# A state-space block with its skip term on GpSimd, a stacked product for the decay sums, and two split strips moved

**Profile.** The page is one execution under the profiler, slowest core; times in us unless marked ns, Lnnn a source line. Parts: engine busy times, 40 slices in busy tenths (PEclk is TensorE's granted clock), DMA queues, the critical chain, the costliest instruction groups (busy, mean ns, idle before and its releaser), DMA issues.

```text
span 1112.7 us, 18849 instructions
## 1 busy us (share of the span) xinstructions
PE 1037.0 (93%) x5566; PEld 562.1 (51%) x5566; DVE 630.1 (57%) x1509; ACT 519.5 (47%) x786; POOL 245.6 (22%) x360
## 2 busy tenths in 40 slices
PE   4799999999978999999999999789999999999977
PEld 1244444444435555656565555545555555655534
DVE  5778787885447677676767766623233332323333
ACT  4666666665436465464637444314233242433423
POOL 0422122221112342525253432400100101000010
PEclk9899999999989999999999999989999999999989
DMA  9999999997897759494957748163745547375200
GB/s 373 416 418 406 383 397 398 388 391 302 343 351 288 268 186 332 156 364 152 354 182 270 267 167 286 55 216 134 247 136 195 193 155 237 119 230 161 75 9 10
DMA packets 75698, 278.46 MB, mean 250 GB/s; under 512 B 8464, under 2 KB 8464, under 8 KB 75280
## 3 DMA queue, kind: packets, MB, share of 16 engines
q1 hardware_dynamic: 74304, 270.57, 65.6%
q10 hardware_dynamic: 720, 5.38, 1.2%
q0 software_dynamic: 640, 2.10, 0.5%
HBM read 208.80 MB, written 69.21 MB: 250 GB/s over the span
## 4 chain that ended last, share of the span: by engine, by line
PE 58%; issue 5%; DVE 4%; ACT 2%; DMA 1%; POOL 1%; DVEq 0%; ACTq 0%; POOLq 0%; SPq 0%
PE b_ps L382 30%; PE acc_ps L382 24%; DVE union L1234 2%; PE tr_ps L382 1%; DMA ring<-adj_dram 1%; PE b_ps L582 1%; DVE halves L319 1%; PE b_ps L535 1%; PE b_ps L536 1%; ACT wide L974 0%; PE b_ps L610 0%; ACT z_t L877 0%; PE tr_ps L405 0%; PE tr_ps L617 0%; DVE x L1364 0%
## 5 line engine op out<-in xcount | busy, mean ns | idle before, releaser
L382 PE MATMUL acc_ps<-ring,feat 128*128 128x512 f16 x768 | 183.4, 382 | 6.7 <-DVE feat L1187 5.9
L319 DVE TENSOR_TENSOR halves<-ring,halves 128x1024 f16<-128x1024 f32 x128 | 152.3, 1219 | 58.8 <-ACT halves L311 58.4
L1364 DVE SCALAR_TENSOR_TENSOR x<-b_ps,gate,x 128x128 f32 (+1 forms) x256 | 72.1, 344 | 157.4 <-PE b_ps L382 157.4
L311 ACT ACTIVATE halves<-ring 128x1024 f16<-128x1024 f32 x128 | 130.6, 1049 | 59.1 <-DMA ring<-adj_dram 39.4
L382 PEld LDWEIGHTS acc_ps<-ring,feat 128*128 128x128 f16 x768 | 75.2, 99 | 93.6 <-issue 18.8
L382 PE MATMUL acc_ps<-halves,feat 128*128 128x512 f16 x384 | 92.8, 393 | 23.5 <-DVE halves L319 15.6
L382 PE MATMUL acc_ps<-halves,sup 128*128 128x512 f16 x384 | 93.3, 391 | 17.6 <-DVE halves L319 14.8
L382 PE MATMUL b_ps<-wide,par 128*128 128x512 f32 x192 | 101.2, 609 | 4.1 <-ACT wide L974 2.0
L319 DVE TENSOR_TENSOR union<-ring,union 128x1024 f16<-128x1024 f32 x64 | 87.2, 1381 | 28.8 <-ACT union L311 28.7
L382 PEld LDWEIGHTS b_ps<-par,wide 128*128 128x128 f32 x640 | 79.9, 191 | 34.9 <-issue 18.9
L974 ACT ACTIVATE wide<-b_ps,bn_f,bn_s 128x512 f32<-128x512 f32 x64 | 49.0, 777 | 90.2 <-PE b_ps L382 90.2
(11 more groups left out here) (188 smaller groups left out, 1517.9 us busy)
## 6 DMA issues: line engine op xcount, KB each, us to landing
ring<-adj_dram SPq DMA_DIRECT2D x192, 512.0 KB, 7.0
ring<-saved_halves SPq DMA_DIRECT2D x192, 512.0 KB, 4.6
saved_halves<-halves SPq DMA_DIRECT2D x88, 512.0 KB, 6.9
saved_halves<-union SPq DMA_DIRECT2D x40, 512.0 KB, 6.2
side<-x_dram SPq DMA_DIRECT2D x4, 512.0 KB, 6.4
out_dram<-x POOLq DMA_DIRECT2D x8, 256.0 KB, 3.8
x<-x_dram ACTq DMA_DIRECT2D x1, 1792.0 KB, 15.4
par<-par_dram ACTq DMA_DIRECT2D x1, 1666.5 KB, 10.3
```

What stands on the lines that cost most here:

```text
L311: nc.scalar.activation(buffer(ph, q)[:, 0], ring[:, q % SLOTS], ACT.Copy).then_inc(hi_done, 1)
L319: dve.tensor_tensor(buffer(ph, q)[:, 1], ring[:, q % SLOTS], buffer(ph, q)[:, 0], ALU.subtract).then_inc(lo_done, 1)
L382: return nc.tensor.matmul(o, l, r, start=start, stop=stop, **k)
L1364: V.scalar_tensor_tensor(out=x[:, t0 + c, :], in0=b7[:, c * D:(c + 1) * D], scalar=gate[:, c, e:e + 1], in1=x[:, t0 + c, :], op0=ALU.mult, ...
```

**Timings so far.**

| | before |
|---|---|
| median of 3 runs | 1115.27 us (1115.2 to 1115.35) |
| profiled execution | 1114.31 us, span 1112.7 us |
| TensorE busy | 1037.0 us, 93% |
| VectorE busy | 630.1 us, 57% |
| ScalarE busy | 519.5 us, 47% |
| GpSimd busy | 245.6 us, 22% |
| mean granted TensorE clock | 0.98 |

**Reference program.**

```python
A_cum = jnp.cumsum(dA, axis=-1)
Lmat = jnp.exp(segsum(dA))                 # exp(A_cum[l] - A_cum[s]) for l >= s, else 0
xdt = xh * dtc[..., None]
Y_diag = jnp.einsum('bcln,bcsn,bhcls,bcshp->bclhp', Cc, Bc, Lmat, xdt)
...
Y_off = jnp.einsum('bcln,bchpn,bhcl->bclhp', Cc, prevs, jnp.exp(A_cum))
Y = (Y_diag + Y_off + xh * D[:, None]).reshape(Bsz, L, D_INNER)
Y = Y * jax.nn.silu(z)
Y = Y * jax.lax.rsqrt(jnp.mean(Y * Y, axis=-1, keepdims=True) + EPS) * norm_w
```

**Modification.** In the second pass:

- The skip term is no longer a product with a diagonal matrix on TensorE. GpSimd multiplies the transposed xh by D (`xd`), adds VectorE's sum (`ya`), then multiplies by silu(z) as before: three GpSimd operations per chunk where there was one.
- The decay sums were one product for the columns and four for the rows, beside the mask. Both parts are now one bf16 product per chunk of a stacked left and right matrix; VectorE builds four left and four right matrices per block, eight operations of 96 x 128.
- The split strips are 0 to 3, 6, 7, 12 and 13; before they were 0 to 3, 6, 7, 11 and 12. AHEAD goes from 4 to 3, and the stores of the split strips are placed accordingly.
- The product with the state comes first in its accumulation group, not last.

```diff
-KINDS = ["V" * 16, "VVVVHHVVHHHVVHHH", "H" * 16]
-AHEAD = 4
-KEEP = (4, 5, 8, 9)
+KINDS = ["V" * 16, "VVVVHHVVHHHHVVHH", "H" * 16]
+AHEAD = 3
+KEEP = (4, 5, 8)
...
-                wait(pe, p1["rows"], 3 * a + 3)
-                hc = slice(c * NH, (c + 1) * NH)
                 mm(b5[:].rearrange("p (h l) -> p h l", h=NH), ident16[:], barred[:].unsqueeze(1).broadcast_to([P, NH, P]),
                    stop=False, skip_group_check=True)
-                mm(b5[:].rearrange("p (h l) -> p h l", h=NH), rows[:], unpick[:, hc].unsqueeze(2).broadcast_to([P, NH, P]),
-                   start=False, stop=False, skip_group_check=True)
-                for h in range(NH):
-                    ins = mm(b5[:, h * P:(h + 1) * P], pick[:, c * NH + h:c * NH + h + 1].broadcast_to([P, P]), rows[:],
-                             start=False, stop=(h == NH - 1), skip_group_check=True)
-                ins.then_inc(p1["rb_ps"], 1)
+                wait(pe, p1["right"], 4 * a + 4)
+                wait(pe, p1["left"], 4 * a + c + 1)
+                mm(b5[:], left[:, c, :], right.rearrange("p h l -> p (h l)"), start=False, skip_group_check=True).then_inc(p1["rb_ps"], 1)
...
                 wait(pe, p1["zs"], 2 * a + 2)
-                for k in range(2):
-                    mm(b6[:, k * P:(k + 1) * P], xs[k][:, cc], skip_d[:, k, :], start=k == 0, stop=False,
-                       skip_group_check=True)
+                mm(b6[:, DI:2 * DI], cs[:, cc], state[i][:], start=True, stop=False, skip_group_check=True)
                 wait(pe, p1["m"], n + 1)
                 wait(pe, p1["xdt"], n + 1)
                 for h in range(NH):
-                    mm(b6[:, h * HD:(h + 1) * HD], decay[i][:, h, :], xdt[i][:, h * HD:(h + 1) * HD],
-                       start=False, stop=False, skip_group_check=True)
-                mm(b6[:, DI:2 * DI], cs[:, cc], state[i][:], start=False, stop=True, skip_group_check=True).then_inc(p1["y_ps"], 1)
+                    ins = mm(b6[:, h * HD:(h + 1) * HD], decay[i][:, h, :], xdt[i][:, h * HD:(h + 1) * HD],
+                             start=False, stop=h == NH - 1, skip_group_check=True)
+                ins.then_inc(p1["y_ps"], 1)
...
                         wait(act, p1["st_ps"], n - 1)
+                        wait(act, p1["xd"], n - 1)
                         A(xt[i][:], b4[:, 0:DI + DS], ACT.Copy).then_inc(p1["xT"], 1)
...
                 else:
-                    lo(AHEAD, 7)
+                    lo(AHEAD, 6)
                 norm_apply(n, lambda c: x[:, t0 + c, :], lambda c: xhat[:, c, :])
-                lo(2 if first else 7, 8)
+                lo(2 if first else 6, 8)
...
+                wait(dve, p1["rows"], 3 * a + 3)
+                for h in range(NH):
+                    V.tensor_scalar(right[:, h], rows[:], picks[:, 2, h:h + 1], picks[:, 4, h:h + 1], ALU.mult, ALU.add).then_inc(p1["right"], 1)
+                for c in range(C):
+                    V.tensor_scalar(left[:, c], rows[:], picks[:, 0, c:c + 1], picks[:, 1, c:c + 1], ALU.mult, ALU.add).then_inc(p1["left"], 1)
                 lo(8, G)
...
+                        wait(pool, p1["yT_ps"], n - 1)
+                        wait(pool, p1["ssq"], n - 1)
+                        Q.tensor_tensor(y2[i][:], xt[i][:, 0:DI], skip_d[:].rearrange("p k d -> p (k d)"), ALU.mult).then_inc(p1["xd"], 1)
                     if 1 <= step <= C:
                         c, n, i = step - 1, C * a + step - 1, (step - 1) % 2
 
                         wait(pool, p1["y"], n + 1)
+                        wait(pool, p1["xd"], n + 1)
+                        Q.tensor_tensor(y2[i][:], y2[i][:], y[i][:], ALU.add).then_inc(p1["ya"], 1)
                         wait(pool, p1["zs"], 2 * a + 2)
-                        wait(pool, p1["yT_ps"], n - 1)
-                        wait(pool, p1["ssq"], n - 1)
-                        Q.tensor_tensor(y2[i][:], y[i][:], zs[:, c, :], ALU.mult).then_inc(p1["y2"], 1)
+                        wait(pool, p1["ya"], n + 1)
+                        Q.tensor_tensor(y2[i][:], y2[i][:], zs[:, c, :], ALU.mult).then_inc(p1["y2"], 1)
```

More of the change, by code:

```diff
@@ L147, in build @@
         da = sb("da", [P, CH])
[L148 to L152, removed]
+        CH2, ROWS = 2 * CH, 6 * CH
+        rest = sb("rest", [CH2, P])
+        mid = sbt("mid", [CH2, P], BF16)
+        rows = sbt("rows", [ROWS, P], BF16)
+        picks = sb("picks", [ROWS, 5, NH])
+        eyes = sb("eyes", [ROWS, 2, C, NH])
+        left, right = (colsum[0:ROWS, k * DI:(k + 1) * DI].bitcast(BF16).rearrange("p (n l) -> p n l", n=NH) for k in range(2))
         ident16 = sbt("ident16", [P, P], BF16)
         barred = sbt("barred", [P, P], BF16)
-        cols = sb("cols", [P, 2, C, NH])
+        acum = sb("acum", [P, 2, CH])
+        cols = sb("cols", [P, C, NH])
         dec = sb("dec", [P, CH])
@@ L229, in build @@
                   "end_ps rowT_ps dec dece xT_ps xT rb_ps ee gt_ps m rest mid rows xdt xdd y_ps y0 y y2 ssq rv rms yT_ps yT o_ps "
-                  "x2 x1b st_ps stmul st fhi flo").split()
+                  "x2 x1b st_ps stmul st fhi flo xd ya left right").split()
         p1 = {n: sem("p1_" + n) for n in names1}
@@ L520, in _ @@
             pe.wait_ge(p0["mg"], NB)
-            pe.wait_ge(rows_set, 12)
+            pe.wait_ge(rows_set, 11)
             pe.wait_ge(prep_dve, 9)
             pe.wait_ge(prep_pool, 8)
-            mm(b6[:, 0:2 * CH], pc("ones", rows=NH), head_in[:].rearrange("p k c h -> p (k c h)")).then_inc(prep_pe, 1)
+            mm(b6[:, 0:2 * CH], pc("ones", rows=NH), head_in[:].rearrange("p k c h -> p (k c h)"), stop=False, skip_group_check=True)
+            mm(b6[:, DI:2 * DI], pc("ones"), skip_d[:].rearrange("p k d -> p (k d)"), start=False, skip_group_check=True).then_inc(prep_pe, 1)
             def chunk_scores(a, c):
@@ L646, in iter1 @@
                     wait(pe, p1["cols"], b)
-                    acum = cols[:, 0, :, :].rearrange("p c h -> p (c h)")
-                    mm(b5[:, 2 * CH:3 * CH], pc("last"), acum).then_inc(p1["end_ps"], 1)
-                    nc.tensor.transpose(b5[0:CH, P:2 * P], acum, ident).then_inc(p1["rowT_ps"], 1)
+                    mm(b5[:, 2 * CH:3 * CH], pc("last"), acum[:, 0]).then_inc(p1["end_ps"], 1)
+                    nc.tensor.transpose(b5[0:CH2, P:2 * P], acum[:].rearrange("p k n -> p (k n)"), ident).then_inc(p1["rowT_ps"], 1)
                 fill(9, 12)
@@ L1072, in prepare @@
                                     ALU.mult).then_inc(prep_dve, 1)
-                V.memset(rows[:], 0.0).then_inc(rows_set, 1)
-                V.memset(pick[:], 0.0).then_inc(rows_set, 1)
-                V.memset(unpick[:], 0.0).then_inc(rows_set, 1)
+                for part in range(3):
+                    at = slice(CH2 * part, CH2 * (part + 1))
+                    eye = par[at, COL["ident"][0] + CH2 * part:COL["ident"][0] + CH2 * (part + 1)]
+                    V.tensor_copy(eyes[at].rearrange("p k c h -> p (k c h)"), eye).then_inc(rows_set, 1)
                 dve.wait_ge(rows_set, 3)
[L1077 to L1081, removed]
+                for k in range(2):
+                    V.tensor_reduce(picks[:, k], eyes[:, k], AX_X, ALU.add).then_inc(rows_set, 1)
+                    V.tensor_reduce(picks[:, 2 + k], eyes[:, 1 - k].rearrange("p c h -> p h c"), AX_X, ALU.add).then_inc(rows_set, 1)
+                dve.wait_ge(rows_set, 7)
+                V.tensor_scalar(picks[:, 4], picks[:, 3], -1.0, None, ALU.mult).then_inc(rows_set, 1)
                 V.tensor_scalar(tri[:], pc("barred"), 0.0, None, ALU.is_equal).then_inc(rows_set, 1)
@@ L1179, in _ @@
             V.tensor_copy(head[:].rearrange("p k n -> p (k n)"), b6[:, 0:2 * CH]).then_inc(prep_dve, 1)
+            V.tensor_copy(skip_d[:].rearrange("p k d -> p (k d)"), b6[:, DI:2 * DI]).then_inc(prep_dve, 1)
             V.memset(xbc[:, :, 0:TAPS - 1], 0.0).then_inc(p1["carry"], 1)
@@ L1238, in iter1 @@
                 taps(2, 1)
-                dt = cols[:, 1].rearrange("p c h -> p (c h)")
+                dt = cols[:].rearrange("p c h -> p (c h)")
                 wait(dve, p1["dtln"], b)
@@ L1245, in iter1 @@
                 taps(1, 2)
-                ac = cols[:, 0].rearrange("p c h -> p (c h)")
                 wait(dve, p1["cums_ps"], b)
-                V.tensor_copy(ac, b5[:, CH:2 * CH]).then_inc(p1["cols"], 1)
+                V.tensor_copy(acum[:], b5[:, CH:2 * CH].unsqueeze(1).broadcast_to([P, 2, CH])).then_inc(p1["cols"], 1)
                 taps(0, 3)
@@ L1252, in iter1 @@
                 wait(dve, p1["rb_ps"], C * a)
-                V.tensor_copy(rows[0:CH, :], b5[0:CH, P:2 * P]).then_inc(p1["rows"], 1)
+                V.tensor_copy(rows[0:CH2, :], b5[0:CH2, P:2 * P]).then_inc(p1["rows"], 1)
                 wait(dve, p1["end_ps"], b)
                 wait(dve, p1["cols"], b)
-                V.tensor_tensor(dec[:], b5[:, 2 * CH:3 * CH], ac, ALU.subtract).then_inc(p1["dec"], 1)
```

(14 more changed lines are left out.)

**Forecast.** The prediction took TensorE to run without gaps, its gain then lost waiting on GpSimd's longer stretch: +0.9 us per block, eight blocks less something for the first and last, about +5 us, giving 1120 us, range 1102 to 1133 us.

**Outcome.** The edit cost 4.6% of the run time.

The changed kernel takes 1168.39 us (median of 4 runs, 1160.73 to 1185.71) against 1115.24 us (median of 4, 1114.55 to 1115.35). The ratio is 1.0459, with a 95% interval of 1.0425 to 1.0492. The kernel became slower by 4.6%, some 53 us by the medians, and lies far above the range of the prediction. The profiled execution took 1166.16 us, its span is 1164.5 us, and the mean granted TensorE clock is 0.931, against 0.98 before.

What follows compares the result with a forecast made beforehand.

Steps and rivals of the forecast that it cites:

- TensorE loses about 0.9 us of work per chunk, 28 us in all: Second-pass chunks: four skip-term passes (0.54 us) and four short products (at most 0.39 us) go, 28 us over 32 chunks.
- The wait of 1.45 us for strip 11 goes and one of up to 1 us for strip 3 comes: TensorE, once per block: strip 11 becomes unsplit, saving 1.45 us; strip 3, split after the block begins, costs up to 1 us.
- VectorE's eight operations cost about 2 us, and the first chunk's sum is ready at nearly the same time: VectorE ahead of the chunks: eight small operations take about 2 us per block; first chunk's sum ready nearly as before.
- GpSimd's stretch grows by 0.9 us per block: GpSimd, first sum to last gating, 13.3 us: six operations add 4.3 us; 0.9 us and 2.5 us come back.
- the last chunk's transpose: End of each block's chunks: TensorE was to spend its gain waiting for this transpose.
- +0.9 us per block: Sum of the terms for each second-pass block, with TensorE's gain spent waiting.
- 8 x 0.9 us: Whole second pass: eight blocks' growth, minus something for the first and last blocks, about +5 us.
- The strongest way to the other side: GpSimd clear of VectorE's splits: stretch shrinks some 3 us, TensorE keeps about 1.8 us per block, 1100 us; faster 0.36.

**Why the prediction was wrong.**

The main cause of the slowdown is TensorE's granted clock. The change takes work from TensorE and gives it to VectorE and GpSimd, which then are late at several places; TensorE waits 1 to 2 us there, and behind these waits it often runs at the lower of its two clock levels, 1.2 in place of 2.4 GHz, for some 7 us in one kind of block and over 20 us in another.

Over seven blocks of the second pass the length times the missing clock share adds up to 51.5 us after and to 3.5 us before (for instance 58.3 us at 0.80 is 11.7 us); the difference of 48 us is an upper bound, since some of the slow time is idle, and the seven blocks grew by 42.5 us (401.8 against 359.3 us). The waits cost their own length as well: in these blocks TensorE's idle time grew by 18.2 us. Its busy time grew by 24.3 us, although products worth about 21 us were gone (28 chunks at 0.75 us, an estimate from the starts of the products at the full clock). So the waiting ate about what the removed work gave back, and the clock, by this estimate some 45 us, made the loss.

Two runs show that the clock costs more than the waits themselves: putting products that add zero into the waits of these blocks, 3.7 us per block, made the changed kernel 29 us faster (1139.4 against 1168.4 us), and with the skip term left on TensorE and the rest of the change kept, two neighbouring blocks with waits equal to 0.01 us took 50.76 us at a clock of 1.00 and 61.34 us at 0.81.

The points of the prediction:

- **TensorE loses about 0.9 us of work per chunk, 28 us in all: right in kind, a little too large, and not to be seen.** Start to start at the full clock, a chunk's outputs shrank from 2.68 to 2.15 us and its decay sums from 0.76 to 0.54 us, together 0.75 us per chunk or 24 us. Yet over the whole kernel TensorE's busy time rose by 30 us. In seven blocks 224 untouched products alone went from 28.1 to 43.3 us.
- **The wait of 1.45 us for strip 11 goes and one of up to 1 us for strip 3 comes: right.** The new one is 0.41 us. The moved strips alone left the time at 1115.01 us, because they also made the first block of the pass longer (63.0 against 58.1 us), which the prediction did not see.
- **VectorE's eight operations cost about 2 us, and the first chunk's sum is ready at nearly the same time: right in its numbers (1.8 us; 32.1 us after the block's start against 32.3), wrong in what followed from them.** The sum was looked at, but not the mask product, which VectorE now makes 1.8 us later (27.6 us after the block's start, 25.8 before). Until VectorE has read the first chunk's scores for it, TensorE may not write the next chunk's to the same place, and it waits 0.98 us. With the mask product made ahead of two of the eight operations and of a layer-norm application, the changed kernel took 1146.5 us.
- **GpSimd's stretch grows by 0.9 us per block: direction right, size too small.** It grew from 13.3 to 15.7 us in a block whose end ran at the low clock, and to 14.7 us in a block at the full clock with the zero products added. The place of the wait was wrong too: TensorE did not wait mainly for the last chunk's transpose, as forecast (4.4 us over the pass), but ahead of it for another operand, which GpSimd makes for the update of the state (10.4 us). That GpSimd stands still beside VectorE's splits is seen again: its addition took 1.71 us beside a split and 0.72 us elsewhere. The Trainium skill, page SBUF — State Buffer, section "SBUF: two separate sides", describes an exclusive lock between a GpSimd operation that reads SBUF and a VectorE operation with two inputs there; this trace agrees, 1.71 us beside the split against 0.72 us.
- **The step that failed is the sum: "+0.9 us per block", TensorE's gain spent in waiting.** It priced a microsecond of waiting as one microsecond and had no term for the clock, taking the 1.00 of the blocks before for given without a reason. Where the clock did hold, the sizes were about right: blocks of 50.8 us against 50.0 with the stacked product and the strips, 51.3 to 52.2 us for the changed kernel with 3.7 us of added products. Where it fell, a block took 53.4 to 58.6 us (59.3 with less overlap at the end of the pass). The first and last blocks, for which the prediction took something off, grew by about 6 us each: 58.1 to 64.0 us and 52.3 to 58.7 us. 8 x 0.9 us became some 53 us.
- **The strongest way to the other side, GpSimd falling clear of the splits, 1100 us: it did not come.** A gain could be had, but by another way: with the skip term left on TensorE and the mask product first, the kernel took 1111.0 us, and 1107.3 us with the first block's splits rearranged, a ratio of 0.9938 (0.9925 to 0.9952) to the kernel before.

Both halves of the change bring the clock down by themselves: the skip term on GpSimd alone 1135.4 us, the stacked product alone 1144.7 us. What stays open is what decides, block by block, whether the clock falls; equal waits were followed by either.

**What to carry to other kernels.**

In this kernel, with TensorE 93% busy at nearly the full clock, work taken off TensorE became a loss because the engines that got it were late by 1 to 2 us. In such a case price a new wait not by its length alone, but also by what the products behind it would take at half the clock, and look for every product that needs what the loaded engine makes or frees, not only for the last one. Put first on the loaded engine what TensorE waits for, and behind it what can come later; here moving six small operations of VectorE was worth 29 to 44 us. To learn whether a loss is the wait or the clock, fill the wait with products that add zero: if the time falls although work was added, as here by 29 us, the clock is most of the loss.

**What the runs showed of the hardware.**

- The granted clock fell to 0.50 in blocks whose longest wait in the chunks was 0.7 to 1.8 us, and stayed there through work without a gap: with the skip term left on TensorE and the rest of the change kept, TensorE was busy for all 21.0 us from 509 to 530 us at 0.50. I had counted on waits of this size to cost their own length. The Trainium skill, page TensorE: Matmul & The Clock Gate, section "HAM oscillation — how this bites in real kernels", tells of a kernel whose waits for a DMA throttle TensorE again in every tile, and advises to restructure the loop so that it stays warm. The trace agrees that waits are followed by half the clock, 0.50 here, though behind waits for VectorE and GpSimd, and filling them gave 29 us.
- The changed kernel differs more from run to run, and with the clock: 1160.7 us at a mean clock of 0.935 to 1170.6 us at 0.924, against 1112.9 to 1116.2 us for the kernel before in all its runs. A falling clock need not bring this: with the skip term alone moved the runs took 1134.4 to 1136.4 us at 0.959 to 0.962.
- Products with zero weights, 17 more per block, were enough to hold the clock at 1.00 in five of the six blocks from the second to the seventh; without them it was 0.80 to 0.94 there.
